# Moving the odd block's layer-norm statistics and affine to other places in a two-block feed-forward loop

## The chip, the cores and the metric

The kernel runs on 8 cores of one Trainium2 chip. Each core takes one sequence of 4096 tokens and nothing is exchanged between cores. The metric is the device time of the slowest core in microseconds (us). Engines are named as in the profile: PE is TensorE (PEld its weight loads), DVE is VectorE, ACT is ScalarE, POOL is GpSimd, SP is SyncE, which here only issues DMAs.

## The reference

One macaron layer on x of shape (8, 4096, 1024): half a feed-forward step, an attention step, half a feed-forward step. The feed-forward step is what the change touches:

```python
def ffn(x):                                   # x is layer-normed, one sequence
    gf = global_net(x.mean(axis=1))           # one number for the sequence
    out = x
    for _ in range(3):
        h = gelu(out @ w1 + b1)               # 1024 -> 1024
        h = gelu(h @ w2 + b2)                 # 1024 -> 512
        h = gelu(h @ w3 + b3)                 # 512 -> 256
        tf = sigmoid(h @ w4 + b4)             # 256 -> 1
        coupling = 0.1 + ar * (0.7 * gf + 0.3 * tf - 0.5) * 2.0
        o_r, o_i, p_r, p_i = split(out, 4)
        out = out + coupling * concat([p_r, -p_i, -o_r, o_i])
    return out

x = x + 0.5 * ffn(layernorm(x))
x = x + attention(layernorm(x))
x = x + 0.5 * ffn(layernorm(x))
```

## The kernel before

A first pass (P0) transposes the input so that features lie on partitions, and gathers the mean for the global net. Then `emit_ffn_pass` runs as p1, the attention as P2, and `emit_ffn_pass` again as p4 with `final_output` set. The change lies in `emit_ffn_pass`, so it acts in p1 and in p4.

A pass works on 8 blocks (`NBLK`) of 512 tokens (`T`), with 1024 features as 8 tiles (`DT`) of 128 partitions. Blocks go in pairs: the loop at its end runs b = 0, 2, 4, 6, with b the even block and b+1 the odd one. Each block goes through:

- `emit_ld`: SyncE loads 2 MB into one of four input buffers (`xbuf`, slot b % 4).
- `emit_ln_stats`: ScalarE squares the block (`xsq_bf`), VectorE casts it to bf16 (`xb_bf`); TensorE adds up both over the features in 16 matmuls with a column of ones into `pR`. VectorE then makes the variance in four small operations on rows of 512, ScalarE does Ln and Exp (with a table load before and after), VectorE one more row.
- `emit_stats_rep`: TensorE spreads scale and shift over the partitions, again into `pR`.
- `emit_ln_affine`: VectorE applies them in 16 operations into `out_f`, which has one buffer for even and one for odd blocks; ScalarE casts `out_f` to bf16 into `xnp`.
- `emit_cycle(b, 0..2)`: TensorE does the four layers in 64, 32, 8 and 2 matmuls, ScalarE Gelu on each 128x512 result. PSUM has two buffers for each of `pH` and `pG`, so TensorE can be two results ahead. Then Tanh on one row (ScalarE), the coefficient row `crow` (VectorE), its broadcast to `pAB` (TensorE) and the twist: 16 VectorE operations which read `xnp` and change `out_f`.
- `emit_cast`: ScalarE casts `out_f` to `xnp` for the next cycle.
- `emit_res`: VectorE adds the residual. In p1 SyncE stores the block. In p4 TensorE transposes it back in four rounds of 8 through both `pH` buffers, VectorE copies each round out, SyncE stores it.

Every engine works through its own instructions in the order in which these functions are called, and waits where a semaphore stands; nothing is reordered. So the order of calls in the loop decides what is queued behind what. The replication matmuls and the sums share `pR`; the affine and the twist share the second half of `pAB` and the buffers `twt0` and `twt1`; rows are shared by all blocks.

Of the kernel before, what the change touches and what calls it, by code (L numbers as in the profile page):

```python
# [16 lines left out]
NBLK = 8  # L17
# [87 lines left out]
def build_program(dump=None):  # L105
# [124 lines left out]
    with st:  # L230
# [669 lines left out]
        def emit_ffn_pass(tag, xin, xout, c0_t, c1_t, final_output):  # L900
            with ExitStack() as ps, nc.named_scope(tag):
# [37 lines left out]
                def xbuf(b):  # L939
                    buf = x_sb if (b // 2) % 2 == 0 else x_sb2  # L940
                    return buf[:, b % 2]
# [10 lines left out]
                with DBlk() as blk:  # L952
# [8 lines left out]
                    def emit_ld(b):  # L961
                        slot = b % 4
                        s_ld = s_ld2[b % 4]

                        @blk.sync
                        def _(q, b=b, slot=slot, s_ld=s_ld):
                            xslot[slot].wait(q)
                            xslot_sc[slot].wait(q)
                            q.dma_start(
                                out=xbuf(b),  # L970
                                in_=xin[:, :, b * T:(b + 1) * T].rearrange("dt p t -> p dt t"),
                            ).then_inc(s_ld.h, 16)
                        s_ld.v += 16
                        st8[(b, "ld")] = s_ld.v
# [81 lines left out]
                    def emit_stats_rep(b):  # L1056
                        rows_done = st8[(b, "rows")]

                        @blk.tensor
                        def _(te, rd=rows_done):  # L1060
                            te.wait_ge(s_ve.h, rd)
                            te.matmul(out=pR[:, 0, :], lhsT=ones_row_f32[:, :],
                                      rhs=row2[:, :], start=True, stop=True)
                            te.matmul(out=pR[:, 1, :], lhsT=ones_row_f32[:, :],
                                      rhs=row3[:, :], start=True, stop=True)\
                                .then_inc(s_te.h, 1)
                        s_te.v += 1
                        ab_done = s_te.v
                        st8[(b, "ab")] = ab_done

                    def emit_ln_affine(b):
                        slot = b % 4
                        ab_done = st8[(b, "ab")]

                        @blk.vector
                        def _(v, slot=slot, b=b, ab=ab_done):
                            v.wait_ge(s_te.h, ab)
                            outf_slot[b % 2].wait(v)
                            pABs.wait(v)
                            v.tensor_copy(out=b_sb[:, :], in_=pR[:, 1, :])  # L1080
                            tq = [pAB[:, 1, :], twt0[:, :], twt1[:, :],
                                  pAB[:, 1, :]]
                            for half in range(2):
                                def do_m(j):
                                    dt = half * 4 + j
                                    v.tensor_tensor(out=tq[j],
                                                    in0=xbuf(b)[:, dt, :],
                                                    in1=pR[:, 0, :], op=ALU.mult)

                                def do_a(j):  # L1090
                                    dt = half * 4 + j
                                    return v.tensor_tensor(
                                        out=out_f[:, b % 2, dt, :],
                                        in0=tq[j], in1=b_sb[:, :], op=ALU.add)
                                do_m(0); do_m(1); do_m(2); do_a(0); do_m(3)
                                do_a(1); do_a(2); i = do_a(3)
                            i.then_inc(s_ve.h, 1)
                        s_ve.v += 1
                        aff_done = s_ve.v
                        pRs.set(s_ve)  # L1100

                        @blk.scalar
                        def _(s, b=b, af=aff_done):
                            s.wait_ge(s_ve.h, af)
                            s.copy(out=xnp[:, b % 2, :, :], in_=out_f[:, b % 2, :, :])\
                                .then_inc(s_sc.h, 1)
                        s_sc.v += 1
                        st8[(b, "rdy")] = ("sc", s_sc.v)
# [172 lines left out]
                    def emit_cast(b):  # L1281
                        tw = st8[(b, "tw")]

                        @blk.scalar
                        def _(s, b=b, tw=tw):
                            s.wait_ge(s_ve.h, tw)
                            s.copy(out=xnp[:, b % 2, :, :],
                                   in_=out_f[:, b % 2, :, :]).then_inc(s_sc.h, 1)
                        s_sc.v += 1
                        st8[(b, "rdy")] = ("sc", s_sc.v)  # L1290
# [78 lines left out]
                    for b in range(0, NBLK, 2):  # L1369
                        if b + 2 < NBLK:  # L1370
                            emit_ld(b + 2)
                            emit_ld(b + 3)
                        emit_cycle(b, 0)
                        emit_cycle(b + 1, 0)
                        emit_cast(b)
                        emit_cast(b + 1)
                        if b + 2 < NBLK:
                            emit_ln_stats(b + 2)
                        emit_cycle(b, 1)
                        if b + 2 < NBLK:  # L1380
                            emit_stats_rep(b + 2)
                        emit_cycle(b + 1, 1)
                        emit_cast(b)
                        emit_cast(b + 1)
                        emit_cycle(b, 2)
                        emit_res(b)
                        if b + 2 < NBLK:
                            emit_ln_affine(b + 2)
                            emit_ln_stats(b + 3)
                        emit_cycle(b + 1, 2)  # L1390
                        if b + 3 < NBLK:
                            emit_stats_rep(b + 3)
                        emit_res(b + 1)
                        if b + 3 < NBLK:
                            emit_ln_affine(b + 3)

                    @blk.sync
                    def _(q, vals=[(s.h, s.v) for s in s_st2]):
                        for h, v_ in vals:
                            q.wait_ge(h, v_)  # L1400

        emit_ffn_pass("p1", x0f, x1f, c0_1, c1_1, False)

        with ExitStack() as ps, nc.named_scope("P2"):
# [712 lines left out]
        with ExitStack() as ps, nc.named_scope("P3"):  # L2117
# [20 lines left out]
            with DBlk() as blk:  # L2138
# [156 lines left out]
                def _(v, wc=gw_ready, bs=bsb):  # L2295
# [9 lines left out]
                           (s_te, s_ve, s_sc), m_ready=(s_ve, s_ve.v))  # L2305

        emit_ffn_pass("p4", x2f, None, c0_2, c1_2, True)

        if dump is not None:
# [50 lines left out]
```

## Time and profile before

| what | us |
|---|---|
| runs of the kernel before | 5170.02 and 5247.93, median 5208.98 |
| profiled execution | 5166.87 |
| span of its slowest core (core 5) | 5165.3 |
| spans of all cores | 5126.4 to 5165.3 |
| PE busy | 2703.5 (52%) |
| DVE busy | 1704.6 (33%) |
| ACT busy | 1255.6 (24%) |
| mean granted TensorE clock | 0.767 on core 5, 0.767 to 0.770 on all |

The page gives busy times as a mean over stages; the cycles of the first feed-forward pass (p1) begin at 670 us and its last residual is at 1817 us, the cycles of the second (p4) begin at 3861 us and go on to the end. Where the work of one engine waits for another is read from the timeline: each row of it has the start in us, the length in us, the engine, the line, the operation with out<-in, the count, and in brackets the idle time of that engine before it and what ended it. Line numbers in these rows are those of helpers (L206, L97), so tiles tell the operations apart.

### The profile page before, as it was taken

The page shows a single profiled execution, that of the slowest core. Times are in us where ns is not written, and L with a number is a line of the kernel's source. Part 1 is how long each engine was busy: PE and PEld are TensorE (multiplying, and loading weights), DVE is VectorE, ACT ScalarE, POOL GpSimd, SP SyncE. Part 2 cuts the span into 40 slices and gives each one's busy share as a digit, 9 for nine tenths or more (in the row PEclk, how much of TensorE's full clock was granted, in tenths as well). Part 3 has the DMA queues.
Part 4 walks back from the last instruction along what each step waited for, and adds up shares of the span by engine and source line. Part 5 has one row for each costly group of instructions (what it writes and reads, how often), then busy time and mean ns, then how long its engine had stood idle before and what let it go on. Part 6 is the DMA issues. An engine that isn't in the chain of part 4 may idle for free. (4 is left out here: it accounts for less than half of the span.)

```text
span 5165.3 us, 34729 instructions; the slowest of 8 cores (5126.4 to 5165.3 us)
## 1 busy us (share of the span) xinstructions
PE 2703.5 (52%) x10855; PEld 1125.4 (22%) x10855; DVE 1704.6 (33%) x2399; ACT 1255.6 (24%) x1457; POOL 222.2 (4%) x203
## 2 busy tenths in 40 slices
PE   1111056564656736766665765853216566456474
PEld 0000022221222312222222322320002222222222
DVE  3222233324233322322331431325532332333333
ACT  1111133332333322023113104101113223232231
POOL 0000000000000011111012002100000000000000
PEclk8555578777878978889888979875558777778686
DMA  3333400101000031231232132141130010010000
GB/s 106 129 131 119 157 0 11 55 1 42 24 17 17 17 102 33 74 86 36 65 82 49 32 101 53 27 121 64 44 118 0 17 49 0 17 49 9 25 1 33
DMA packets 358786, 272.80 MB, mean 53 GB/s; under 512 B 271541, under 2 KB 273617, under 8 KB 358610
## 3 DMA queue, kind: packets, MB, share of 16 engines
q1 hardware_dynamic: 358610, 270.59, 17.5%
q8 instruction: 94, 1.54, 0.1%
q14 instruction: 82, 0.67, 0.0%
HBM read 192.96 MB, written 77.59 MB: 52 GB/s over the span
## 5 line engine op out<-in xcount | busy, mean ns | idle before, releaser
L206 PE MATMUL p1pH<-p1xnp,p1cw 128*128 128x512 bf16 x1536 | 406.3, 432 | 157.4 <-ACT p1h L97 144.5
L206 PE MATMUL p4pH<-p4xnp,p4cw 128*128 128x512 bf16 x1536 | 411.0, 436 | 125.3 <-ACT p4h L97 104.8
L206 PE MATMUL ptr<-idf,x0t 128*128 128x128 f32 x256 | 58.7, 404 | 434.4 <-DMA x0t<-hs 336.1
L206 PEld LDWEIGHTS p1pH<-p1xnp,p1cw 128*128 128x128 bf16 x1536 | 164.0, 109 | 404.5 <-issue 271.5
L206 PEld LDWEIGHTS p4pH<-p4xnp,p4cw 128*128 128x128 bf16 x1536 | 165.1, 109 | 372.3 <-issue 241.9
L206 PE MATMUL pA_<-xn_p,wq_strip 128*128 128x512 bf16 x512 | 136.0, 417 | 167.6 <-DVE xn_p L97 107.3
L97 DVE TENSOR_SCALAR p4crow<-row,c 1x512 bf16<-1x512 f32 x24 | 12.8, 534 | 637.5 <-ACT row L97 637.5
L97 DVE TENSOR_SCALAR p1crow<-row,c 1x512 bf16<-1x512 f32 x24 | 12.8, 533 | 615.0 <-ACT row L97 615.0
L206 PE MATMUL p4pG<-p4h,p4cw 128*128 128x512 bf16 (+1 forms) x816 | 183.8, 379 | 57.5 <-ACT p4h L97 57.5
L206 PE MATMUL p1pG<-p1h,p1cw 128*128 128x512 bf16 (+1 forms) x816 | 183.8, 379 | 57.5 <-ACT p1h L97 57.5
L97 ACT ACTIVATE row<-row 1x512 f32<-1x512 f32 x80 | 50.1, 626 | 661.9 <-DVE row L97 659.6
L97 DVE CAST v_bf<-pB_ 128x512 bf16<-128x512 f32 x64 | 44.3, 692 | 490.1 <-PE pB_ L206 490.1
L97 ACT ACTIVATE p4h<-p4pH,b1c 128x512 bf16<-128x512 f32 x192 | 131.9, 687 | 287.9 <-PE p4pH L206 286.6
L97 ACT ACTIVATE p1h<-p1pH,b1c 128x512 bf16<-128x512 f32 x192 | 131.9, 687 | 250.8 <-PE p1pH L206 249.2
L97 ACT CAST p4xnp<-p4outf 128x4096 bf16<-128x4096 f32 x24 | 86.4, 3599 | 375.0 <-DVE p4outf L97 375.0
L97 POOL TENSOR_TENSOR sq_bf<-t_rb,t_eb 128x512 bf16<-128x512 bf16 x64 | 73.5, 1149 | 2393.3 <-ACT t_eb L97 2272.9
L206 PE MATMUL pA_<-xn_p,wk_strip 128*128 128x512 bf16 x512 | 120.8, 378 | 97.1 <-ACT t_eb L97 97.1
L97 ACT ACTIVATE t_rb<-pA_ 128x512 bf16<-128x512 f32 x128 | 76.4, 597 | 348.3 <-PE pA_ L206 173.7
L206 PE MATMUL p1pR<-xb_bf,ones_col_bf 128*1 128x512 bf16 x64 | 27.8, 614 | 254.0 <-ACT xsq_bf L97 254.0
L97 ACT CAST S_bfs<-S_f 128x1024 bf16<-128x1024 f32 x56 | 58.5, 1044 | 415.7 <-PE pB_ L206 295.1
L97 ACT CAST p1xnp<-p1outf 128x4096 bf16<-128x4096 f32 x24 | 86.4, 3599 | 282.7 <-DVE p1outf L97 282.7
L206 PE MATMUL pD_<-xn_bf,wo_strip 128*128 128x512 bf16 x512 | 125.7, 398 | 54.2 <-DMA wo_strip<-awo 49.7
(218 smaller groups left out, 4356.2 us busy)
## 6 DMA issues: line engine op xcount, KB each, us to landing
x_sb<-x2f SPq DMA_DIRECT2D x12, 2048.0 KB, 8.9
x0t<-hs SPq DMA_DIRECT2D x8, 2048.0 KB, 8.3
x0f<-stg SPq DMA_DIRECT2D x8, 2048.0 KB, 7.9
x_sb<-x1f SPq DMA_DIRECT2D x8, 2048.0 KB, 9.2
wq_strip<-awq SPq DMA_DIRECT2D x64, 256.0 KB, 3.3
wk_strip<-awk SPq DMA_DIRECT2D x64, 256.0 KB, 3.1
wq_strip<-awm SPq DMA_DIRECT2D x64, 256.0 KB, 3.2
wo_strip<-awo SPq DMA_DIRECT2D x64, 256.0 KB, 3.6
```

The costliest lines, as they stand in the source:

```text
L97: res = fn(*args, **kw)
L206: i = getattr(e, name)(*a, **kw)
```

## The change

The order of calls in the pair loop is changed, nothing else. The odd block's `emit_ln_stats` goes from ahead of `emit_cycle(b + 1, 2)` to behind it. Its `emit_stats_rep` and `emit_ln_affine` go from the end of the iteration into the next one, behind `emit_cycle(b, 0)`, where the same block is called b + 1. Blocks 0 and 1 keep their layer norm ahead of the loop.

```diff
                         emit_cycle(b, 0)
+                        if b > 0:
+                            emit_stats_rep(b + 1)
+                            emit_ln_affine(b + 1)
                         emit_cycle(b + 1, 0)
                         emit_cast(b)
                         emit_cast(b + 1)
...
                         emit_res(b)
                         if b + 2 < NBLK:
                             emit_ln_affine(b + 2)
-                            emit_ln_stats(b + 3)
                         emit_cycle(b + 1, 2)
                         if b + 3 < NBLK:
-                            emit_stats_rep(b + 3)
+                            emit_ln_stats(b + 3)
                         emit_res(b + 1)
-                        if b + 3 < NBLK:
-                            emit_ln_affine(b + 3)
```

## Rows read from the trace of the kernel before

**Rows 1.** Costliest groups, the page: count, busy us, mean ns, idle before.

```profile
L206 PE MATMUL p4pH<-p4xnp,p4cw 128*128 128x512 bf16 x1536 | 411.0, 436 | 125.3 <-ACT p4h L97 104.8
...
L97 DVE TENSOR_SCALAR p4crow<-row,c 1x512 bf16<-1x512 f32 x24 | 12.8, 534 | 637.5 <-ACT row L97 637.5
```

**Rows 2.** TensorE timeline, p1, C: start us, length, operation, count, idle before.

```profile
883.11 0.37 PE L206 MATMUL p1pAB<-p1crow,ones_row_bf 1*128 1x512 bf16 x1 [1.67 <-DVE p1crow L97]
...
918.92 3.53 PE L206 MATMUL p1pR<-xb_bf,ones_col_bf 128*1 128x512 bf16 x8 [35.44 <-ACT xsq_bf L97]
...
958.64 0.37 PE L206 MATMUL p1pAB<-p1crow,ones_row_bf 1*128 1x512 bf16 x1 [1.67 <-DVE p1crow L97]
```

**Rows 3.** TensorE timeline, p1, pair 2/3: D, then E.

```profile
961.44 6.18 PE L206 MATMUL p1pH<-p1xnp,p1cw 128*128 128x512 bf16 x16
...
991.22 11.85 PE L206 MATMUL p1pH<-p1xnp,p1cw 128*128 128x512 bf16 x48 [23.60 <-ACT p1h L97]
...
1017.79 0.56 PE L206 MATMUL p1pAB<-p1crow,ones_row_bf 1*128 1x512 bf16 x1 [1.67 <-DVE p1crow L97]
...
1048.36 0.41 PE L206 MATMUL p1pAB<-p1crow,ones_row_bf 1*128 1x512 bf16 x1 [1.67 <-DVE p1crow L97]
```

**Rows 4.** TensorE timeline, p4: C, D and E of the first pairs.

```profile
4075.00 0.37 PE L206 MATMUL p4pAB<-p4crow,ones_row_bf 1*128 1x512 bf16 x1 [1.67 <-DVE p4crow L97]
...
4091.67 1.94 PE L206 MATMUL p4pH<-idf,x_sb 128*128 128x128 f32 x8 [16.30 <-DVE x_sb L97]
...
4125.96 3.57 PE L206 MATMUL p4pR<-xb_bf,ones_col_bf 128*1 128x512 bf16 x8 [20.92 <-ACT xsq_bf L97]
...
4129.33 2.62 PE L206 MATMUL p4pR<-xsq_bf,ones_col_bf 128*1 128x512 bf16 x8
...
4167.12 0.37 PE L206 MATMUL p4pAB<-p4crow,ones_row_bf 1*128 1x512 bf16 x1 [1.67 <-DVE p4crow L97]
...
4184.06 1.94 PE L206 MATMUL p4pH<-idf,x_sb 128*128 128x128 f32 x8 [14.11 <-DVE x_sb L97]
...
4199.39 5.12 PE L206 MATMUL p4pH<-p4xnp,p4cw 128*128 128x512 bf16 x16 [1.82 <-DVE p4otok L97]
...
4242.56 0.37 PE L206 MATMUL p4pAB<-p4crow,ones_row_bf 1*128 1x512 bf16 x1 [1.67 <-DVE p4crow L97]
...
4273.36 0.37 PE L206 MATMUL p4pAB<-p4crow,ones_row_bf 1*128 1x512 bf16 x1 [1.67 <-DVE p4crow L97]
```

**Rows 5.** VectorE timeline, p1: twist, residual and affine in D.

```profile
959.12 0.69 DVE L97 TENSOR_TENSOR p1pAB<-p1xnp,p1pAB 128x512 f32<-128x512 bf16 x1 [0.73 <-PE p1pAB L206]
...
970.44 4.42 DVE L97 SCALAR_TENSOR_TENSOR x_sb<-p1outf,x_sb 128x4096 f32<-128x4096 f32 x1 [0.15 <-DVE p1outf L97]
...
975.04 0.69 DVE L97 COPY b_sb<-p1pR 128x512 f32<-128x512 f32 x1 [0.17 <-DVE x_sb L97]
...
986.11 0.69 DVE L97 TENSOR_TENSOR p1outf<-p1pAB,b_sb 128x512 f32<-128x512 f32 x1
```

**Rows 6.** ScalarE timeline, p1: the cast that ends D's wait.

```profile
986.88 3.60 ACT L97 CAST p1xnp<-p1outf 128x4096 bf16<-128x4096 f32 x1 [29.14 <-DVE p1outf L97]
```

**Rows 7.** VectorE timeline, p1: cast for the statistics and row work in C.

```profile
911.24 2.28 DVE L97 CAST xb_bf<-p1xsb 128x4096 bf16<-128x4096 f32 x1
...
924.28 0.68 DVE L97 COPY row<-p1pR 1x512 f32<-1x512 f32 x1 [10.76 <-PE p1pR L206]
...
929.81 0.68 DVE L97 SCALAR_TENSOR_TENSOR row<-row 1x512 f32<-1x512 f32 x1 [2.85 <-ACT row L97]
```

**Rows 8.** TensorE timeline, p4: a cycle right behind transposes, ScalarE free.

```profile
5100.01 15.73 PE L206 MATMUL p4pH<-p4xnp,p4cw 128*128 128x512 bf16 x64 [1.83 <-DVE p4otok L97]
...
5130.38 0.37 PE L206 MATMUL p4pAB<-p4crow,ones_row_bf 1*128 1x512 bf16 x1 [1.67 <-DVE p4crow L97]
```

**Rows 9.** By stretch, D of p1: PE, PEld, DVE, ACT, POOL, clock, DMA.

```profile
967.70:991.20 23.50, 0.00 (x0) 0.01 (x1) 17.95 (x22) 4.23 (x3) 0.00 (x0) 0.55 0.65 214
...
991.20:1003.00 11.80, 11.78 (x48) 4.96 (x48) 0.00 (x0) 4.08 (x6) 0.00 (x0) 0.88 0.30 110
```


## The prediction

> **What bounds the kernel now.** I read the costliest groups of the page first, then the TensorE timeline of p1 and p4 from one coefficient broadcast to the next, then VectorE and ScalarE in the same stretches. In the groups [rows 1], TensorE has its largest block in the first-layer matmuls of each pass, with a wait for ScalarE of 104.8 us in p4 alone; VectorE meanwhile stands idle 637.5 us in front of 24 coefficient rows, 26.6 us each. So within a cycle VectorE waits for TensorE and ScalarE, and between cycles it is the other way round: no engine is full, and the time is the sum of a chain through all of them. I therefore measure from one broadcast matmul (out `pAB`, the last TensorE work of a cycle) to the next. For the pair tail I call the stretch that ends in cycle (b+1, 2) C, the next, that ends in cycle (b+2, 0), D, and the one after, that ends in cycle (b+3, 0), E. The first pair gives:
>
> C in p1: 883.11 to 958.64, 75.53 us [rows 2]. TensorE stands 35.44 us before the 16 sums, since twist, residual, affine, cast and square all come first. D in p1: 958.64 to 1017.79, 59.15 us [rows 2, 3]. 16 matmuls of the next cycle run at once, then TensorE stands 23.60 us, because ScalarE must do the odd block's cast before the first Gelu. E in p1: 1017.79 to 1048.36, 30.57 us, a cycle with no wait in front [rows 3]. In p4 the same three are 4075.00 to 4167.12, 92.12 us; to 4242.56, 75.44 us; to 4273.36, 30.80 us [rows 4]; they are longer by four rounds of transposes. Three pairs in each pass have these stretches, and the other two pairs repeat them within 2 us, so every sum below is taken times three.
>
> **The change part by part.** No arithmetic is added or removed. Statistics of the odd block (b+3) go behind cycle (b+1, 2); its replication and affine, with the cast to `xnp` on ScalarE, go behind cycle (b+2, 0). All issues of SyncE keep their order; the store of block b+1 waits for a residual that comes later by the row work, and behind it wait only loads for two cycles ahead, so I price DMA at nothing. If that cover were gone, it would be one 2 MB transfer, of which p1 shows no wait in C to E.
>
> *C afterwards.* TensorE finds cycle (b+1, 2) ready, runs 16 matmuls, and ScalarE's first Gelu waits for the cast of block b+2, behind twist, residual and affine. That is exactly what D is today: same engines, same order. So C becomes 59.15 us in p1 and 75.44 us in p4. It saves 75.53 - 59.15 = 16.4 us and 92.12 - 75.44 = 16.7 us. What is gone: the cast for the statistics, the square queued behind the `xnp` cast, 16 sums, the row work and two table switches.
>
> *D afterwards.* From the broadcast: 0.48 us to the twist, which starts at 959.12; the residual starts at 970.44, 0.15 us behind the twist's end, so the twist ends at 970.29, 11.65 us after the broadcast [rows 2, 5]. Then the cast to `xb` of 2.28 us [rows 7] and about 0.4 us to TensorE: the sums start at +14.3. The square is hidden: ScalarE does it during the twist, right behind Tanh. From the first sum to the next broadcast C shows 958.64 - 918.92 = 39.72 us [rows 2] and p4's C 4167.12 - 4125.96 = 41.16 us [rows 4]; nothing in it depends on what lay before. The row work and the table switches lie in it, with 16 matmuls beside them. D in p1 is then 14.3 + 40.5 = 54.8 us (54.0 to 55.5), 4.3 us less than now.
>
> In p4 the transposes of block b+1 wait for its residual, and the residual now stands behind the row work on VectorE. Sums start at +14.3 and end 4131.95 - 4125.96 = 6.0 us later [rows 4]. VectorE's first row starts about 0.2 us behind them; the last starts 929.81 - 924.28 = 5.5 us later and takes 0.68; the residual takes 4.42 [rows 5, 7], with hand-overs of 0.15 and 0.4: 11.4 us. Transposes and copies take 4199.39 - 4184.06 = 15.3 us [rows 4]. Then comes a full cycle with ScalarE free, 5130.38 - 5100.01 = 30.4 us [rows 8]. Sum: 14.3 + 6.0 + 11.4 + 15.3 + 30.4 = 77.4 us, against 75.44: a loss of 2.0 us. Here the row work is no longer beside matmuls.
>
> *E afterwards.* This is the price. TensorE ends cycle (b+2, 0) and its next work is cycle (b+3, 0), whose very first matmul reads `xnp` of the odd block. In VectorE's queue the affine stands behind the twist of cycle (b+2, 0), and the cast behind the affine. None of TensorE's work can go first, except the four small matmuls of the replication, which lie beside the twist. Terms: 0.48 to the twist; twist 11.17 and 0.17 [rows 5]; affine with its copy 975.04 to 986.80, 11.76 [rows 5]; 0.08 and cast 3.60 [rows 5, 6]; 0.36 to TensorE. Together 27.6 us of empty TensorE. Then the cycle itself, 30.3 us warm: the first row to the last of [rows 8] gives 30.4. And the restart at the low clock: after the 35.44 us wait 8 sums took 3.53 us where 8 of the 64 matmuls in [rows 8] took 8 x 0.246 = 2.0, so 1.6 us; 16 matmuls in [rows 3] took 6.18 us against 3.9, so 2.3 us. I take 2.0. E becomes 27.6 + 30.3 + 2.0 = 59.9 us in both passes; it costs 29.3 us in p1 and 29.1 us in p4.
>
> *Sum.* p1: -16.4 - 4.3 + 29.3 = +8.6 us a pair. p4: -16.7 + 2.0 + 29.1 = +14.4 us a pair. Three of each: 26 + 43 = +69 us. The profiled execution took 5166.87 us (span 5165.3, 1.6 us around it), so the sum is 5236 us. The two runs shown are 5170.02 and 5247.93, median 5208.98, so the profiled execution lies with the lower one, and a median of the changed kernel can lie some 40 us above my sum for the same reason.
>
> The clock: in the 23.50 us of D in which TensorE did nothing it was granted 0.55, about the lower level of 1.2 GHz, and 0.88 in the 11.80 us of 48 matmuls behind it, so it came back quickly to 2.4 GHz [rows 9]. By those rows I charge E only 2.0 us. The Trainium skill (TensorE: Matmul & The Clock Gate, Seeing it yourself) warns that the gate has been seen stuck at a low ratio for 50 us and more. No row here shows it; by that rule the restarted cycle would stay slow, which is the third rival.
>
> **The rivals.** *First, the affine is covered* (faster). VectorE has 26.6 us of idle time in front of each coefficient row [rows 1], longer than the affine's 11.8 us, and `pR` and the input are ready. Were the affine and cast done there, E would stay at 30.6 us and the sum would be p1 -20.7, p4 -14.7 a pair, times three -106 us: 5061 us, 2.1% faster. It decides from the point where E costs less than 17.7 us, the mean of those two gains. Against it: the affine's code comes after `emit_cycle(b, 0)`, VectorE works in order, and the coefficient row that it waits for stands ahead of it.
>
> *Second, C does not shrink* (slower). If another wait ended in the same place, say ScalarE reaching the Gelu only when it does now, the gain of 16.4 and 16.7 us would be lost, 99 us in all: 5335 us. Against it stands D of today, which is this very order.
>
> *Third, the clock stays low after the wait in E* (slower). The 64 first-layer matmuls at 3.53 / 8 = 0.44 us instead of 0.246 cost 12.5 us, 10.5 more than I charge, in six places: 63 us, so 5299 us. Against it are the 0.88 of [rows 9] and the 11.85 us for 48 matmuls behind 23.60 us idle [rows 3].
>
> **How the numbers follow.** My forecast has 0.85, the first rival 0.04, the second 0.05, the third 0.06. The time is 5236 us. Its own uncertainty is 0.7 us for each p1 D, about 1 for each p4 D, 0.5 for each E, at most 3 x 0.7 + 3 x 1 + 6 x 0.5 = 8 us if all go one way; C repeats rows to about 2 us, another 12. That is 5216 to 5256; upwards the 40 us of the median's place are added, to 5296, and the third rival lies at its edge. I give 5212 to 5296. Two per cent, about what a measurement of this kernel can tell from no change, is 103 us around 5167. My sum is +1.3%, within it. Faster has the first rival, 0.04 with its point at the bound, so 0.03. Slower has the second and the third, 0.11, and 0.05 from the upper edge of the forecast: 0.16. The same has the rest, 0.81.
>
> **What would show it.** C: no long wait before sums in front of cycle (b+1, 2); 16 matmuls right behind the broadcast (p1), then a wait of about 23.6 us for ScalarE; broadcast to broadcast 59 and 75 us. D: sums starting 14.3 us behind the broadcast; 55 us in p1, 77 in p4, with p4's transposes starting near +31.7. E: TensorE idle for 27 us on the `xnp` cast, then 64 matmuls of which the first ones are slow; 60 us. I am wrong if E reads under 50 us, if C stays over 70 us in p1, or if stretches outside C, D and E move by more than a few us.

## The result, and the profile after

The changed kernel takes 1.0133 times the kernel before, 95% interval 1.0104 to 1.0162. Its median is 5245.48 us over 11 runs (5219.84 to 5373.78), that of the kernel before 5200.92 us over 10 runs. Some executions of either kernel come out some per cent longer, with a whole die at a lower clock; ratios here are made without them. The profiled executions give the same picture: 5221.62 us with a span of 5220.0, against 5166.87 and 5165.3. So the change costs 55 us in the profiled executions; 69 had been forecast, and each part moved the way that was forecast. The ratio's interval, taken of 5166.87, is 54 to 84 us and would allow either number; what follows goes by the stretches of the two profiled executions.

Two groups of the page of the changed kernel come first, columns as in [rows 1]:

```profile
L206 PE MATMUL p4pH<-p4xnp,p4cw 128*128 128x512 bf16 x1536 | 409.6, 435 | 192.2 <-ACT p4h L97 93.5
...
L97 DVE TENSOR_SCALAR p4crow<-row,c 1x512 bf16<-1x512 f32 x24 | 12.8, 534 | 690.8 <-ACT row L97 690.8
```

The matmuls are busy for 409.6 us, where they were for 411.0, and wait 192.2 us instead of 125.3. ScalarE's Gelu explains 93.5 of it, less than the 104.8 of [rows 1]; what is new is another releaser, and the timeline shows it. Next is TensorE of the changed kernel in p1, first pair, answering to [rows 2, 3]:

```profile
883.26 0.37 PE L206 MATMUL p1pAB<-p1crow,ones_row_bf 1*128 1x512 bf16 x1 [1.67 <-DVE p1crow L97]
883.64 5.30 PE L206 MATMUL p1pH<-p1xnp,p1cw 128*128 128x512 bf16 x16
915.90 12.03 PE L206 MATMUL p1pH<-p1xnp,p1cw 128*128 128x512 bf16 x48 [26.96 <-ACT p1h L97]
...
942.64 0.38 PE L206 MATMUL p1pAB<-p1crow,ones_row_bf 1*128 1x512 bf16 x1 [1.67 <-DVE p1crow L97]
956.79 3.43 PE L206 MATMUL p1pR<-xb_bf,ones_col_bf 128*1 128x512 bf16 x8 [13.77 <-DVE xb_bf L97]
...
996.56 0.37 PE L206 MATMUL p1pAB<-p1crow,ones_row_bf 1*128 1x512 bf16 x1 [1.67 <-DVE p1crow L97]
996.78 2.90 PE L206 MATMUL p1pR<-row,ones_row_f 1*128 1x512 f32 x4
1024.29 15.89 PE L206 MATMUL p1pH<-p1xnp,p1cw 128*128 128x512 bf16 x64 [24.61 <-ACT p1xnp L97]
...
1054.82 0.37 PE L206 MATMUL p1pAB<-p1crow,ones_row_bf 1*128 1x512 bf16 x1 [1.67 <-DVE p1crow L97]
```

From broadcast to broadcast, C is 942.64 - 883.26 = 59.38 us, D 53.92 and E 58.26. In C the 16 matmuls go at once and the wait for ScalarE follows, as in D of the kernel before. In E nothing runs but the small replication, then 24.61 us pass until ScalarE's cast of `xnp`. The same in p4, answering to [rows 4]:

```profile
4170.99 0.37 PE L206 MATMUL p4pAB<-p4crow,ones_row_bf 1*128 1x512 bf16 x1 [1.83 <-DVE p4crow L97]
4185.14 3.57 PE L206 MATMUL p4pR<-xb_bf,ones_col_bf 128*1 128x512 bf16 x8 [13.78 <-DVE xb_bf L97]
4188.51 2.12 PE L206 MATMUL p4pR<-xsq_bf,ones_col_bf 128*1 128x512 bf16 x8
4201.64 1.94 PE L206 MATMUL p4pH<-idf,x_sb 128*128 128x128 f32 x8 [11.01 <-DVE x_sb L97]
...
4216.97 4.93 PE L206 MATMUL p4pH<-p4xnp,p4cw 128*128 128x512 bf16 x16 [1.83 <-DVE p4otok L97]
...
4247.53 0.58 PE L206 MATMUL p4pAB<-p4crow,ones_row_bf 1*128 1x512 bf16 x1 [1.67 <-DVE p4crow L97]
...
4275.47 16.75 PE L206 MATMUL p4pH<-p4xnp,p4cw 128*128 128x512 bf16 x64 [23.94 <-ACT p4xnp L97]
...
4306.85 0.37 PE L206 MATMUL p4pAB<-p4crow,ones_row_bf 1*128 1x512 bf16 x1 [1.67 <-DVE p4crow L97]
```

D is 76.54 us: the transposes start 30.65 us behind the broadcast, since their residual now stands behind 16 sums and the row work (11.01 us idle). E is 59.32 us. The means over the three pairs of each pass, worked out from such rows of the two traces:

| stretch | before | forecast | changed | three pairs, difference |
|---|---|---|---|---|
| C in p1 | 75.5 | 59.2 | 59.3 | -48.3 |
| D in p1 | 60.3 | 54.8 | 54.8 | -16.5 |
| E in p1 | 30.1 | 59.9 | 58.4 | +85.1 |
| C in p4 | 92.4 | 75.4 | 75.4 | -51.0 |
| D in p4 | 75.4 | 77.4 | 77.2 | +5.2 |
| E in p4 | 30.7 | 59.9 | 59.0 | +85.1 |

They add up to +59.6 us; from the first broadcast to the last of a pass the difference is +21.7 us in p1 and +34.2 in p4, 55.9 in all. The other stretches moved by -3.7 us together.

VectorE and then ScalarE of the changed kernel in E of p1, answering to [rows 5, 6]:

```profile
997.04 0.70 DVE L97 TENSOR_TENSOR p1pAB<-p1xnp,p1pAB 128x512 f32<-128x512 bf16 x1 [0.73 <-PE p1pAB L206]
...
1008.31 0.69 DVE L97 COPY b_sb<-p1pR 128x512 f32<-128x512 f32 x1
...
1019.55 0.69 DVE L97 TENSOR_TENSOR p1outf<-p1pAB,b_sb 128x512 f32<-128x512 f32 x1
```

```profile
1020.33 3.60 ACT L97 CAST p1xnp<-p1outf 128x4096 bf16<-128x4096 f32 x1 [24.66 <-DVE p1outf L97]
```

Twist from 997.04, affine from 1008.31 to 1020.24, cast to 1023.93: three pieces end to end, and TensorE starts 0.36 us behind them.

### The profile page after: what moved, and what is told of

Its sections match the earlier page's. It is cut to its first block and busy times, and to the rows that moved or that the text cites. A ratio compares the mean times of both kernels' runs of the same rounds, so it can differ in the third digit from the quotient of the medians.

```text
span 5220.0 us, 34729 instructions; the slowest of 8 cores (5186.3 to 5220.0 us)
## 1 busy us (share of the span) xinstructions
PE 2701.0 (52%) x10855; PEld 1125.7 (22%) x10855; DVE 1704.9 (33%) x2399; ACT 1255.4 (24%) x1457; POOL 222.5 (4%) x203
## 5 line engine op out<-in xcount | busy, mean ns | idle before, releaser
L206 PE MATMUL p4pH<-p4xnp,p4cw 128*128 128x512 bf16 x1536 | 409.6, 435 | 192.2 <-ACT p4h L97 93.5
L206 PE MATMUL pA_<-sq_bf,S_bfs 128*128 128x512 bf16 x448 | 117.2, 409 | 69.2 <-DMA wq_strip<-awm 67.3
```

The lines of the kernel that those rows point to most:

```text
L206: i = getattr(e, name)(*a, **kw)
```

## The experiments

**Each half of the change alone.** The first kernel moves only the statistics:

```diff
                         if b + 2 < NBLK:
                             emit_ln_affine(b + 2)
-                            emit_ln_stats(b + 3)
                         emit_cycle(b + 1, 2)
                         if b + 3 < NBLK:
+                            emit_ln_stats(b + 3)
                             emit_stats_rep(b + 3)
                         emit_res(b + 1)
```

> Only the odd block's statistics go behind cycle (b+1, 2); replication and affine stay at the end of the iteration. My theory (each stretch is a chain through the queues; stretches from broadcast to broadcast add up): C falls to 59.4 us in p1 and 75.4 in p4 as in the changed kernel. D gets longer, since the affine and the cast now stand behind sums, row work and residual: in p1 14.3 + 5.1 + 6.4 + 4.6 + 11.9 + 3.7 + 27.4 = 73.4 us, in p4 90. E stays at 30.6. Sum -13 us on 5165. Rival (the gain of C is a gain of the kernel, the loss belongs to the affine's move alone): C gains 33 us a pair over both passes with D unchanged, -99 us.

Measured: 0.9971 of the kernel before, 0.9951 to 0.999, a small gain; the profiled execution took 5152.42 us, 14 less than that of the kernel before (13 had been expected). C is 59.4 us in p1 and 75.3 in p4, D 75.6 and 91.5 (means of three): 16 and 17 us less, 15 and 16 us more. TensorE of this kernel in D of p1:

```profile
955.86 3.44 PE L206 MATMUL p1pR<-xb_bf,ones_col_bf 128*1 128x512 bf16 x8 [13.78 <-DVE xb_bf L97]
...
967.48 3.75 PE L206 MATMUL p1pR<-row,ones_row_f 1*128 1x512 f32 x4 [6.46 <-DVE row L97]
971.16 6.05 PE L206 MATMUL p1pH<-p1xnp,p1cw 128*128 128x512 bf16 x16
989.45 12.34 PE L206 MATMUL p1pH<-p1xnp,p1cw 128*128 128x512 bf16 x48 [12.24 <-ACT p1h L97]
```

Nearly all of the gain of C reappears in D as waits for VectorE's cast, for the rows, and at last for the affine and cast (12.24 us). The rival, with a free gain of 99 us, falls.

The second kernel moves only the affine:

```diff
                         emit_cycle(b, 0)
+                        if b > 0:
+                            emit_stats_rep(b + 1)
+                            emit_ln_affine(b + 1)
                         emit_cycle(b + 1, 0)
...
                         emit_cycle(b + 1, 2)
-                        if b + 3 < NBLK:
-                            emit_stats_rep(b + 3)
                         emit_res(b + 1)
-                        if b + 3 < NBLK:
-                            emit_ln_affine(b + 3)
```

> Only the odd block's replication and affine go behind cycle (b, 0) of the next iteration; statistics stay where they were. My theory: C stays 75.5 and 92.4 us; D falls to a bare cycle, 30.6 us in p1, and to 16.9 + 15.3 + 30.4 = 62.7 us in p4; E rises to 58.4 and 58.9. Sum about -2 us in p1 and +46 us in p4, +44 us in all, about 1.0085. Rival (effects of the two moves are independent, each as in the changed kernel): this part would give the changed kernel's +55 us less that of the statistics' move alone (-13 us), +68 us.

There is no ratio for this kernel; its lowest run is 5206.26 us, beside 5158.16 of the kernel before on the same chip, 48 us more where 44 had been expected. I read core 5, as for the kernel before: C 75.6, D 30.7, E 58.4 us in p1; C 92.4, D 62.4, E 58.0 in p4. The two passes, from first to last broadcast, are 2.0 us shorter and 41.0 us longer than before. Core 5, TensorE, D and E of p1:

```profile
955.35 0.37 PE L206 MATMUL p1pAB<-p1crow,ones_row_bf 1*128 1x512 bf16 x1 [1.67 <-DVE p1crow L97]
955.68 15.66 PE L206 MATMUL p1pH<-p1xnp,p1cw 128*128 128x512 bf16 x64
...
986.13 0.37 PE L206 MATMUL p1pAB<-p1crow,ones_row_bf 1*128 1x512 bf16 x1 [1.67 <-DVE p1crow L97]
...
1013.86 15.98 PE L206 MATMUL p1pH<-p1xnp,p1cw 128*128 128x512 bf16 x64 [24.79 <-ACT p1xnp L97]
```

In p1 the wait has gone whole from D (29.6 us less) to E (28.3 us more): an exchange with next to no gain. In p4 D gets back only 13 us, because transposes had covered part of that wait: in p4's D of the kernel before TensorE stood only 10.82 us for the Gelu, where it stood 23.60 us in p1 [rows 3]:

```profile
4215.34 12.59 PE L206 MATMUL p4pH<-p4xnp,p4cw 128*128 128x512 bf16 x48 [10.82 <-ACT p4h L97]
```

E pays 27 us in p4 all the same. On that core the span grew by only 20.6 us (5185.9 against 5165.3): the stretch between the two passes, which the move does not touch, was 17 us shorter. That stays open; in two executions of one kernel (the next experiment) it differed by 8 us. Counted from first to last broadcast of the two passes, the halves are -9 us (p1 +3.4, p4 -12.2) and +39 us. Were they independent, as the rival has it, the whole would be +30; it is +56. Once the affine no longer stands in D, the statistics put into D lengthen a cycle that had no wait left beside which they could lie: 54.8 us against 30.7 in p1.

**The place of the affine in VectorE's queue.** Two kernels keep the work of E and change only what it is queued behind. The function is split, so that ScalarE's cast can be placed by itself (`emit_ln_cast`). On the kernel before:

```diff
                         emit_cycle(b, 0)
+                        if b > 0:
+                            emit_ln_cast(b + 1)
                         emit_cycle(b + 1, 0)
...
                         if b + 3 < NBLK:
-                            emit_ln_affine(b + 3)
+                            emit_ln_affine(b + 3, cast=False)
```

> The kernel before, with one change: ScalarE's cast of the odd block's layer norm is queued behind cycle (b, 0) of the next iteration; the affine on VectorE stays where it was, ahead of that cycle. My theory (E costs 28 us because VectorE's affine stands behind the twist, not because of its length): D falls to 30.6 us in p1 and 62.7 in p4, since nothing holds ScalarE's Gelu; E is a cycle with one cast in front, 33.2 us. C unchanged. Sum (30.6 + 33.2 - 89.7) x 3 = -78 us in p1, (62.7 + 33.4 - 106.1) x 3 = -30 us in p4: 5057 us, 0.979. Rival (VectorE has no room: its 28 us of twist, residual and affine push out the next coefficient row): E stays near 31 + 12 us and D rises likewise; the gain is under 40 us.

Its profiled execution took 5062.87 us, the three timed runs beside it 5236 to 5244 us, which gives no ratio. The same kernel, run again:

> The same kernel as e3_affine_early_cast_late, timed again: 5063 us in its profiled execution, so 0.98 of the kernel before. Rival: what its first timing showed, no gain beside a chip-wide disturbance.

Measured the second time: 0.9767, 0.9685 to 0.9849, three of its runs between 5073 and 5079 us. TensorE in D and E of p1, from the first profiled execution:

```profile
957.02 0.37 PE L206 MATMUL p1pAB<-p1crow,ones_row_bf 1*128 1x512 bf16 x1 [1.67 <-DVE p1crow L97]
957.24 2.66 PE L206 MATMUL p1pR<-row,ones_row_f 1*128 1x512 f32 x4
959.83 16.53 PE L206 MATMUL p1pH<-p1xnp,p1cw 128*128 128x512 bf16 x64
...
991.08 0.37 PE L206 MATMUL p1pAB<-p1crow,ones_row_bf 1*128 1x512 bf16 x1 [1.67 <-DVE p1crow L97]
994.04 16.49 PE L206 MATMUL p1pH<-p1xnp,p1cw 128*128 128x512 bf16 x64 [2.58 <-ACT p1xnp L97]
```

and VectorE of the same kernel at the end of D:

```profile
984.50 0.69 DVE L97 TENSOR_TENSOR p1outf<-p1pAB,b_sb 128x512 f32<-128x512 f32 x1
990.29 0.54 DVE L97 TENSOR_SCALAR p1crow<-row,c 1x512 bf16<-1x512 f32 x1 [5.11 <-ACT row L97]
```

D and E are 34.06 us each, where they were 59.15 and 30.57: the affine ends at 985.19 and still leaves VectorE 5.11 us of idle time before the coefficient row. I had expected 30.6 us for D and missed that the replication (2.66 us) stands ahead of this cycle. In p4 D is 62.4 us (62.7 expected) and E 33.6. The affine now lies in VectorE's idle time in front of a coefficient row, as the first rival of the prediction had it, though on the kernel before and not on the changed one.

The same on the changed kernel, with replication and affine of the odd block ahead of `emit_cycle(b, 0)` and the cast behind it:

```diff
+                        if b > 0:
+                            emit_stats_rep(b + 1)
+                            emit_ln_affine(b + 1, cast=False)
                         emit_cycle(b, 0)
                         if b > 0:
-                            emit_stats_rep(b + 1)
-                            emit_ln_affine(b + 1)
+                            emit_ln_cast(b + 1)
                         emit_cycle(b + 1, 0)
```

> The changed kernel, with replication and affine of the odd block queued ahead of cycle (b, 0), and only the cast behind it. My theory: C stays at 59.4 and 75.4; E falls from 58.4 to 33.3 us in both passes; D rises, since TensorE's replication now waits for the last row ahead of the cycle: 59.5 us in p1, 80 in p4. Sum 152 against 165 a pair in p1 and 189 against 198.5 in p4: -69 us against the kernel before, about 0.987. Rival (the wait in E is that of the cast or of the restart, not of the affine's place in VectorE's queue): E stays over 50 us and the kernel stays slower than before.

Measured: 0.9876, 0.9833 to 0.9918. E is 33.7 us on average in p1 and 33.8 in p4; D 61.1 and 79.0 (59.5 and 80 expected), longer than in the changed kernel, since TensorE now waits there for the rows (6.46 us in the first pair) and replicates before its first 64 matmuls can start; C as in the changed kernel. TensorE in E of p1 (the 64 matmuls now wait 2.59 us where they waited 24.61):

```profile
1002.00 0.37 PE L206 MATMUL p1pAB<-p1crow,ones_row_bf 1*128 1x512 bf16 x1 [1.66 <-DVE p1crow L97]
1004.96 16.42 PE L206 MATMUL p1pH<-p1xnp,p1cw 128*128 128x512 bf16 x64 [2.59 <-ACT p1xnp L97]
```

So it is the place behind the twist that costs E 25 us, six times, and not the length of the affine or of the cast. One more edit of order takes the changed kernel from 1.3% slower to 1.2% faster than the kernel before.

**What a restart at the low clock costs.** I had charged E 2.0 us for it, and measured E was 0.9 to 1.5 us below my sum. By stretch, first three of the kernel before, the end of a cycle and the one that follows at once, then two of the changed kernel in E (columns as in [rows 9]):

```profile
707.40:714.00 6.60, 2.79 (x12) 0.91 (x11) 0.53 (x1) 2.74 (x4) 0.00 (x0) 1.00 0.00 0
714.05:717.50 3.45, 3.45 (x10) 1.21 (x10) 3.12 (x5) 0.00 (x0) 0.00 (x0) 0.51 0.00 0
717.50:729.70 12.20, 12.20 (x57) 5.34 (x55) 7.39 (x12) 4.81 (x7) 0.00 (x0) 1.00 0.01 1
```

```profile
1024.29:1028.00 3.71, 3.71 (x9) 1.28 (x10) 0.00 (x0) 0.04 (x1) 0.00 (x0) 0.50 0.00 0
1028.00:1036.00 8.00, 8.00 (x38) 3.66 (x37) 0.00 (x0) 3.39 (x5) 0.00 (x0) 0.99 0.01 2
```

They are alike: the first 9 or 10 matmuls run at about 0.5 of the clock, 1.2 GHz, whether TensorE has stood for 25 us or comes out of the sparse end of a cycle. Three more stretches belong beside them: the start of the cycle of [rows 8] in the kernel before, the start of E in the third pair of its p1, and the first E of p4 in the changed kernel, which came back later:

```profile
5100.01:5103.50 3.49, 3.49 (x9) 1.28 (x10) 0.00 (x0) 0.00 (x0) 0.00 (x0) 0.50 0.38 150
1627.45:1630.95 3.50, 3.50 (x18) 1.61 (x18) 3.16 (x5) 0.69 (x1) 0.00 (x0) 1.00 0.00 0
```

```profile
4275.47:4279.20 3.73, 3.73 (x9) 1.28 (x10) 0.00 (x0) 0.06 (x1) 0.00 (x0) 0.50 0.00 0
4279.20:4283.00 3.80, 3.80 (x15) 1.53 (x14) 0.00 (x0) 1.31 (x2) 0.00 (x0) 0.75 0.00 0
```

So the cycle of [rows 8], taken as warm in the prediction, began at 0.50. And the clock does not fall every time: behind the same work, the cycle at 1627.45 began at 1.00, and its stretch took 28.95 us where the others like it took 30.6. Why it was spared stays open. To test whether the work at the end of a cycle decides, the kernel before gets 8 more matmuls in each cycle, whose result is not used:

```diff
                             i.then_inc(s_te.h, 1)
+                            for kt in range(8):
+                                te.matmul(out=pG_[:, 1, :],
+                                          lhsT=cw2_sb[:, kt, 384:512],
+                                          rhs=h1_bf[:, b % 2, kt, :],
+                                          start=(kt == 0), stop=(kt == 7))
```

> The kernel before, with 8 more matmuls of 128x512 behind the fourth layer of each cycle, whose result nobody reads (384 more matmuls over both passes). It asks whether the restart at the low clock is part of every cycle: in the kernel before, the first 9 or 10 matmuls of a cycle that follows at once run at 0.51. Theory A (the short waits of the third and fourth layer and of the coefficient let the clock fall, and work in them keeps it): in cycles that follow at once the first matmuls run at 0.9 or more, the stretch of 30.6 us falls to about 29; some 10 such stretches, so -15 to -20 us in all. Theory B (the clock falls in any case): nothing falls, and the extra matmuls cost 0 to 0.5 us a cycle, +0 to +24 us.

TensorE of this kernel, the cycle that answers to the one at 714.05, and the clock in its first part:

```profile
709.88 0.39 PE L206 MATMUL p1pAB<-p1crow,ones_row_bf 1*128 1x512 bf16 x1
710.20 13.99 PE L206 MATMUL p1pH<-p1xnp,p1cw 128*128 128x512 bf16 x64
...
738.92 0.39 PE L206 MATMUL p1pAB<-p1crow,ones_row_bf 1*128 1x512 bf16 x1
```

```profile
710.20:713.70 3.50, 3.50 (x18) 1.61 (x18) 3.13 (x5) 0.69 (x1) 0.00 (x0) 1.00 0.00 0
```

The granted clock is 1.00 in the first 3.50 us and 18 matmuls go there instead of 10; the 64 take 13.99 us. The stretch falls from 30.63 to 29.04 us, and stretches with a replication from 34.06 to 30.76. Theory A holds by the trace. The gain is larger than I had expected (49 us and not 15 to 20). The eleven stretches like that of 30.6 us give 16 us together, as expected; what I had left out are the six with one, 3.3 us each and 20 in all. Some 6 us more lie in the other stretches, and the last 8 outside the two passes, where executions of one kernel differ by as much. C and D did not get shorter: behind a wait of 26.93 us the first 3.50 us of the 48 matmuls in D still had a clock of 0.50. The ratio is 0.989 with 0.9708 to 1.0073, unclear by itself; the 49 us are those of its profiled execution, 5117.70 us, against that of the kernel before.

**A faster version.** If it is the queue position that costs, the same remedy fits other places. In the next kernel each cast of the odd block goes behind the next cycle of the even one, on top of the early affine:

```diff
                         emit_cycle(b + 1, 0)
                         emit_cast(b)
-                        emit_cast(b + 1)
                         if b + 2 < NBLK:
                             emit_ln_stats(b + 2)
                         emit_cycle(b, 1)
...
+                        emit_cast(b + 1)
                         emit_cycle(b + 1, 1)
                         emit_cast(b)
-                        emit_cast(b + 1)
                         emit_cycle(b, 2)
+                        emit_cast(b + 1)
```

> As the kernel with the affine early and its cast late, and each cast of the odd block between cycles is queued on ScalarE behind the Gelus of the even block's next cycle, not ahead of them. My theory (an instruction that waits costs what is queued behind it): the stretch from (b+1, 1) to (b, 2) falls from 44.1 to 33.6 us; the one from (b+1, 0) to (b, 1) with statistics from 60.8 to 54.8 us, now held by VectorE's twist and cast as D in the changed kernel; C and D unchanged. About 16 us a pair with statistics, -124 us more in all: 4935 us. Rival (ScalarE's cast is hidden where it stands, the stretch is bound by VectorE's twist): these stretches stay at 44 and 60 us, no gain.

Measured: 0.9518, 0.9451 to 0.9585, median 4942.18 us. The stretch up to (b, 2) is 34.1 us (44.1 before), the one with statistics 53.9 to 54.3 (60.8 before); the rival falls.

Then the inputs of the sums go ahead. `emit_ln_stats` is split into the square, the cast and the rest:

```diff
+                            emit_xb(b + 3)
                         emit_cycle(b, 2)
...
                         emit_res(b)
-                            emit_ln_affine(b + 2)
-                            emit_ln_stats(b + 3)
+                            emit_sq(b + 3)
+                            emit_ln_affine(b + 2, cast=False)
                         emit_cycle(b + 1, 2)
+                            emit_ln_cast(b + 2)
+                            emit_ln_stats(b + 3)
                             emit_stats_rep(b + 3)
```

The same is done for block b+2 around `emit_cycle(b + 1, 0)`, and the load of the even block is issued a residual earlier.

> As the last, and the square and the cast for the statistics are queued ahead of the cycle behind which the sums stand; the cast of the even block's layer norm goes behind cycle (b+1, 2), and the odd block's statistics go there too, as in the changed kernel, with replication and affine behind them. My theory: C falls to about 33.6 us in p1 and 62.4 in p4; D is 52 us in p1 and 71 in p4, held by the row work; (b+1, 0) to (b, 1) is 46 us. 4743 us, about 0.92. Rival (VectorE or ScalarE has no room left and Gelus start late): C over 45 us in p1, and more than 4850 us in all.

Measured: 0.9159, 0.9044 to 0.9275, its profiled execution 4754.10 us. C is 34.3 us in p1 and 62.4 in p4, D 52.7 and 68.9, the stretch with the even block's statistics 46.9; the rival falls. TensorE at the end of C and in D of p1:

```profile
856.13 0.37 PE L206 MATMUL p1pAB<-p1crow,ones_row_bf 1*128 1x512 bf16 x1 [1.67 <-DVE p1crow L97]
859.12 16.48 PE L206 MATMUL p1pH<-p1xnp,p1cw 128*128 128x512 bf16 x64 [2.62 <-ACT p1xnp L97]
...
890.32 0.37 PE L206 MATMUL p1pAB<-p1crow,ones_row_bf 1*128 1x512 bf16 x1 [1.67 <-DVE p1crow L97]
890.66 2.75 PE L206 MATMUL p1pR<-xb_bf,ones_col_bf 128*1 128x512 bf16 x8
...
908.28 3.75 PE L206 MATMUL p1pR<-row,ones_row_f 1*128 1x512 f32 x4 [12.32 <-DVE row L97]
```

The sums start 0.34 us behind the broadcast, where they came 35.81 us behind it in [rows 2] and 14.15 us in D of the changed kernel. Here the statistics stand where the changed kernel put them: that move is good once everything they need is queued ahead.

Two last kernels add the 8 matmuls to this one, once behind the fourth layer, and once more behind the broadcast.

> The fastest kernel so far (inputs early, all casts late) with the 8 matmuls behind the fourth layer. In that kernel TensorE waits 2.6 to 3.0 us for a cast in front of almost every cycle, and its stretches read 34.1 us. If the clock holds over that wait, they fall to about 31.5 us (1.7 to 3.3 us each for some 30 stretches): -50 to -90 us, 4670 to 4710 us. If it doesn't, nothing is gained: the extra matmuls cost 0 to 0.3 us each time, 4750 to 4770 us.

> The same with 8 more such matmuls behind the coefficient broadcast, where TensorE waits for the cast. They take 1.8 us of that wait at full clock. If the clock needs work in that wait, this kernel gets the 31.5 us stretches also where the other stays at 34: 4670 to 4700 us. Where sums or replication follow at once they are in the way and cost 1.8 us each, up to 20 us in all.

The first has no ratio; its profiled execution took 4704.65 us, and stretches read 31.6 or 33.3 us where they were 34.1. The second is 0.9076, 0.899 to 0.9162, its three lowest runs between 4699.79 and 4715.84 us; on core 1 most stretches read 31.6 to 32.8. The gain of about 50 us in the lowest runs is as expected, but the intervals of this and of the kernel without the extra matmuls overlap, so it is likely and not settled, and which of the two ways is better is open.

## Why the prediction was right

*C afterwards.* Right: 59.3 and 75.4 us, forecast 59.15 and 75.44. The figure was taken whole from a stretch that already ran in this order, and needed no price of its own.

*D afterwards.* Right in sign and size: 54.8 us in p1, and 77.2 in p4 against 77.4. The sums start 14.15 us behind the broadcast in both passes (forecast 14.3), p4's transposes 30.65 (forecast 31.7; the sums took 5.5 us there and not 6.0). I took the first pair's 59.15 as D before in p1, where the three have a mean of 60.3: 3.4 us of gain in p1 that the sum left out.

*E afterwards.* The mechanism is right: the cast ends the wait, and it lasts 27.7 us from broadcast to first matmul (forecast 27.6). The size was 1.5 us too high in p1 and 0.9 in p4. The term that was off is the 2.0 us for the restart at the low clock, added to "30.3 us warm". That cycle, of [rows 8], was not warm: it began at 0.50 for 3.49 us, as its row above shows. The restart was counted twice; the 0.246 us a matmul taken as the warm pace comes from the same cycle. A stretch that starts at 1.00 reads 29.0 us (28.95 in the kernel before, 29.04 with 8 more matmuls). The first E of p4 is 1.1 us longer than that of p1, since the clock came back later there: its 64 matmuls took 16.75 us, against 15.89.

*DMA at nothing.* Nothing in the traces contradicts it: neither C, D nor E has a wait for a transfer in the changed kernel.

*The rivals.* The second did not occur, and the third neither: in p1's first E the clock was back at 0.99 behind the first 3.7 us, in p4's it was still at 0.75 in the next 3.80. A clock stuck low for 50 us, of which the Trainium skill warns (TensorE: Matmul & The Clock Gate, Seeing it yourself), neither of these two cycles shows. The first did not occur in the changed kernel for the reason given; the experiment on the kernel before made it occur and got 22 us a pair in p1 from it, from 59.15 + 30.57 to 2 x 34.06, and 10 in p4.

*The sum.* Of the 13 us between +69 and +56, some 5 are E, 4 D, and 4 the other stretches, which I had taken as fixed. Single ones among them moved by 1.7 to 2.3 us either way, the size of a restart that falls or is spared; that this is the cause is not shown for each. The median of all runs, 5245.48 us, lies closer to the forecast of 5236 us than the profiled execution does, but by luck: the sum stands on the profiled execution, and there it was 14 us too high. The lower end of the range, 5212 us, is 4 us below what its own terms give; nothing hangs on it.

## What to carry to other kernels

When each engine works in order, ask of a piece of work not how long it is but what it is queued behind and what is queued behind it. A move that takes a wait out of one place is worth only the difference to the wait that it makes elsewhere, so measure from one common event to the next over all the stretches that the move touches, and price a new order by a stretch that already runs in that order. Work whose inputs are ready belongs ahead of an instruction that waits; work that is needed only one cycle later belongs behind it.

## What the runs showed of the hardware

In the kernel before, a TensorE that had run at a granted clock of 1.00 up to the end of a cycle began the next at 0.51 for 3.45 us, although it had not stood idle for more than 1.7 us at a time in between; only 10 matmuls and the broadcast ran in the 6.60 us between. That is not a certainty: behind the same work another cycle began at 1.00. Eight unused matmuls there kept the clock at 1.00 and made the cycle 1.6 us shorter, and a cycle behind a replication 3.3 us shorter, the cost of the matmuls included: they took some 1.8 us (10 matmuls took 2.42 us where 2 had taken 0.59), in which TensorE would otherwise have waited.
